# Softmax attention: fp16 halves of the probabilities turned by DMA, scores from row halves, outputs seven heads behind

**Profile.** The page is one execution under the profiler, slowest core; times in us unless marked ns, Lnnn a source line. Parts: engine busy times, 40 slices in busy tenths (PEclk is TensorE's granted clock), DMA queues, the critical chain, the costliest instruction groups (busy, mean ns, idle before and its releaser), DMA issues. The chain is left out here.

```text
span 2836.1 us, 65146 instructions
## 1 busy us (share of the span) xinstructions
PE 2209.7 (78%) x16651; PEld 1788.7 (63%) x16651; DVE 2273.0 (80%) x8251; ACT 1826.8 (64%) x4872; POOL 1424.3 (50%) x1384
## 2 busy tenths in 40 slices
PE   2329994773349992188759999999999999997787
PEld 2329884553239882156537777777777777775565
DVE  5428997875339995789769999999999999997897
ACT  3215552543225551456459999999999999996564
POOL 5755775006747775256414444444444444443555
PEclk9999997885569996599879999999999999998999
DMA  5134443302144444200023333333333333331000
GB/s 175 53 91 124 128 128 93 99 22 104 53 101 131 130 124 148 82 1 0 30 60 92 93 92 92 92 92 92 93 93 92 93 93 93 93 93 44 11 22 27
DMA packets 277442, 238.97 MB, mean 84 GB/s; under 512 B 35732, under 2 KB 262868, under 8 KB 276484
## 3 DMA queue, kind: packets, MB, share of 16 engines
q1 hardware_dynamic: 254644, 196.20, 26.4%
q0 software_dynamic: 17408, 35.82, 3.9%
q10 hardware_dynamic: 5200, 4.84, 0.5%
HBM read 59.31 MB, written 44.24 MB: 37 GB/s over the span
## 5 line engine op out<-in xcount | busy, mean ns | idle before, releaser
L2201 POOL TENSOR_TENSOR p_prob<-p_prob,p_inverse 128x512 f32<-128x512 f32 x512 | 532.3, 1040 | 663.1 <-DVE p_inverse L2029 663.1
L2120 ACT ACTIVATE p_prob<-p_neg,p_neg_max 128x256 f32<-128x256 f32 x1024 | 511.9, 509 | 10.7 <-DVE p_neg_max L2023 9.3
L2033 DVE SCALAR_TENSOR_TENSOR p_probT<-p_t_ps,p_probT 128x512 f16<-128x512 f32 x512 | 351.8, 687 | 66.1 <-ACT p_probT L2126 50.0
L2023 DVE CUSTOM_DVE_ANT_0 p_neg<-p_s_ps,top_bias 128x256 f32<-128x256 f32 x1024 | 390.3, 418 | 12.4 <-PE p_s_ps L2273 12.1
L1032 POOL DMA_INDIRECT results_by_token<-p_e_result,p_e_slot x288 | 283.8, 986 | 156.6 <-DVE p_e_result L975 80.1
L2126 ACT ACTIVATE p_probT<-p_t_ps 128x512 f16<-128x512 f32 x512 | 306.4, 598 | 20.1 <-issue 16.9
L2282 PE MATMUL p_t_ps<-top_ident,p_prob 128*128 128x128 f32 x2048 | 310.9, 274 | 1.1 <-POOL p_prob L2201 0.9
L718 POOL DMA_INDIRECT rows_by_expert<-p_r_z,p_r_target x256 | 247.4, 967 | 123.8 <-issue 103.5
L869 PE MATMUL p_e_o_ps<-p_w,p_e_hT 128*128 x2304 | 281.2, 275 | 0.4
L2227 PE MATMUL p_o_ps<-p_probT,p_val 128*128 128x256 f16 x1024 | 279.3, 273 | 1.5 <-DVE p_probT L2033 0.5
L2229 PE MATMUL p_o_ps<-p_probT,p_val 128*128 128x256 f16 x1024 | 279.1, 273 | 0.0
(11 more groups left out here) (281 smaller groups left out, 5718.4 us busy)
## 6 DMA issues: line engine op xcount, KB each, us to landing
p_k_stack<-p_qkT SPq DMA_DIRECT2D x512, 128.0 KB, 2.3
p_q_stack<-p_qkT SPq DMA_DIRECT2D x512, 64.0 KB
p_e_z<-rows_by_expert SPq DMA_DIRECT2D x144, 129.0 KB
p_e_affine<-p_affine SPq DMA_DIRECT2D x144, 128.0 KB, 2.0
p_got<-results_by_token SPq DMA_DIRECT2D x64, 256.0 KB, 2.8
p_e_b<-p_b SPq DMA_DIRECT2D x144, 64.0 KB
results_by_token<-p_e_result,p_e_slot POOLq DMA_INDIRECT x288
p_r_w<-in_w SPq DMA_DIRECT2D x2, 2048.0 KB, 10.5
```

What stands on the lines that cost most here:

```text
L2023: ins = v.tensor_tensor_reduce(neg[k % 2][:, t, :], s_ps[k % 2][:, t, :], bias[:, t, h, :], -1.0 / SCORE_SCALE, HUGE, ALU.add, ALU.min, ne ...
L2033: v.scalar_tensor_tensor(probT[k % 2][:, 1, :, :], t_ps[k % 2][:], PROB_SCALE, probT[k % 2][:, 0, :, :], ALU.mult, ALU.subtract).then_inc( ...
L2120: ins = act.activation(prob[k % PROBS][:, t, :], neg[k % 2][:, t, :], ACT.Exp, bias=neg_max[k % 2][:, t:t + 1], scale=-1.0, accum_out=tota ...
L2201: pool.tensor_tensor(prob[k % PROBS][:], prob[k % PROBS][:], inverse[k % PROBS][:].unsqueeze(2).to_broadcast([P, SEQ_TILES, SEQ]), ALU.mult)\
```

**Old kernel.**

| | before |
|---|---|
| median time of a launch | 2836.32 us |
| profiled execution, its own time | 2837.94 us |
| profiled execution, span of the core | 2836.1 us |
| granted TensorE clock, mean over the span | 0.914 |
| busy: PE, DVE, ACT, POOL | 2209.7, 2273.0, 1826.8, 1424.3 us |
| attention's steady stretch, by the busy slices of the span | about 1420 to 2550 us |

**Reference program.**

```python
q, k, v = (shape(hidden_states @ w) for w in (w_q, w_k, w_v))       # 16 heads of 64
scores = einsum('bhqd,bhkd->bhqk', q, k) + position_bias            # 256 x 256 for each head
attn = softmax(scores, axis=-1)
ctx = einsum('bhqk,bhkd->bhqd', attn, v)
return transpose(ctx, (0, 2, 1, 3)).reshape(B, S, 1024) @ w_o
x = x + _L1_attn_ref(_layernorm(x), ...)
```

**Patch.** The queries and keys are no longer stacked: scores are made by twelve matmuls of 64 rows for two heads, alternating between the upper and the lower row half, each half into its own PSUM bank (four banks in place of two). The fp32 probabilities are no longer turned by TensorE. They are scaled and split into fp16 halves as they lie: for even units GpSimd makes the high half and VectorE the low one, for odd units GpSimd normalises, ScalarE makes the high half and GpSimd the low one. SyncE then turns both halves of a unit, 128 x 1024 fp16, in one DMA transpose, into one of eight buffers. Outputs run seven units behind in place of two, and the projections of the values come one quad later than before.

```diff
-PROBS = 4
+PROBS = 8
+SCORES = 4
+TURNS = 8
+NEGS = 4
+OUTPUT_LAG = 7
...
-        q_stack = [m.sb(f"q_stack{b}", [P, QUAD, GN], F16) for b in range(2)]
-        k_stack = [m.sb(f"k_stack{b}", [P, 2, QUAD, GN], F16) for b in range(2)]
         val = [m.sb(f"val{b}", [P, 2, GT, QUAD * D], F16) for b in range(2)]
-        neg = [m.sb(f"neg{b}", [P, SEQ_TILES, SEQ]) for b in range(2)]
-        neg_max = [m.sb(f"neg_max{b}", [P, SEQ_TILES]) for b in range(2)]
+        neg = [m.sb(f"neg{b}", [P, SEQ_TILES, SEQ]) for b in range(NEGS)]
+        neg_max = [m.sb(f"neg_max{b}", [P, SEQ_TILES]) for b in range(NEGS)]
         prob = [m.sb(f"prob{b}", [P, SEQ_TILES, SEQ]) for b in range(PROBS)]
         total = [m.sb(f"total{b}", [P, SEQ_TILES]) for b in range(PROBS)]
         inverse = [m.sb(f"inverse{b}", [P, SEQ_TILES]) for b in range(PROBS)]
-        probT = [m.sb(f"probT{b}", [P, 2, SEQ_TILES, SEQ], F16) for b in range(2)]
+        parts = [m.sb(f"parts{b}", [P, 2, SEQ_TILES, SEQ], F16) for b in range(PROBS)]
+        probT = [m.sb(f"probT{b}", [P, 2, SEQ_TILES, SEQ_TILES, P], F16) for b in range(TURNS)]
+        scaled_inverse = [m.sb(f"scaled_inverse{b}", [P, SEQ_TILES]) for b in range(PROBS)]
         outT = [m.sb(f"outT{b}", [P, SEQ]) for b in range(GROUP_SEQS)]
 
-        s_ps = [m.ps(f"s_ps{b}", [P, SEQ_TILES, SEQ]) for b in range(2)]
-        t_ps = [m.ps(f"t_ps{b}", [P, SEQ_TILES, SEQ]) for b in range(2)]
+        s_ps = [m.ps(f"s_ps{b}", [P, SEQ_TILES, SEQ]) for b in range(SCORES)]
...
+            def turn_parts(i, k):
+
+                sp.wait_ge(part_low[k % 2], pair_use(i, k))
+                sp.sem_inc(carried, 1)
+                if not early(i, k, TURNS):
+                    sp.wait_ge(o_read, i * GROUP_UNITS + (k - TURNS + 1))
                     sp.sem_inc(carried, 1)
-                for pair in range(QUAD_PAIRS):
-                    sp.wait_ge(act_taken, g_ready(i, g, pair))
...
-            def keep_low_probT(i, k):
-                v.wait_ge(probT_high, i * GROUP_UNITS + (k + 1))
-                v.scalar_tensor_tensor(probT[k % 2][:, 1, :, :], t_ps[k % 2][:], PROB_SCALE, probT[k % 2][:, 0, :, :],
-                                       ALU.mult, ALU.subtract).then_inc(probT_low, 1)
+            def low_part(i, k):
+                v.wait_ge(part_high[0], pair_use(i, k))
+                for t in range(SEQ_TILES):
+                    ins = v.scalar_tensor_tensor(parts[k % PROBS][:, LOW, t, :], prob[k % PROBS][:, t, :],
+                                                 scaled_inverse[k % PROBS][:, t:t + 1], parts[k % PROBS][:, HIGH, t, :], ALU.mult, ALU.subtract)
+                ins.then_inc(part_low[0], 1)
...
+                    if k + 3 < GROUP_UNITS or ahead:
+                        biased_max(*unit_behind(i, k, 3))
+                    if has_slot(g, j // 2, ahead):
+                        (keep_low_second if j % 2 else keep_low_first)(*projection(i, g, j // 2))
+                    if k % 2 == 1:
+                        low_part(i, k - 1)
...
+            def high_part(i, k):
+                act.wait_ge(normalised, pair_use(i, k))
+                if not early(i, k, PROBS):
+                    act.wait_ge(turned[k % TURNS], 16 * turn_use(i, k - PROBS))
+                act.activation(parts[k % PROBS][:, HIGH, :, :], prob[k % PROBS][:], ACT.Copy).then_inc(part_high[1], 1)
+
             def exponent(i, k):
                 act.wait_ge(max_ready, i * GROUP_UNITS + (k + 1))
                 if not early(i, k, PROBS):
-                    act.wait_ge(turned, i * GROUP_UNITS + (k - PROBS + 1))
+                    act.wait_ge(part_low[k % 2], pair_use(i, k - PROBS))
                 for t in range(SEQ_TILES):
-                    ins = act.activation(prob[k % PROBS][:, t, :], neg[k % 2][:, t, :], ACT.Exp, bias=neg_max[k % 2][:, t:t + 1],
+                    ins = act.activation(prob[k % PROBS][:, t, :], neg[k % NEGS][:, t, :], ACT.Exp, bias=neg_max[k % NEGS][:, t:t + 1],
                                          scale=-1.0, accum_out=total[k % PROBS][:, t:t + 1])
                 ins.then_inc(exp_ready, 1)
-
-            def keep_high_probT(i, k):
...
         def _(pool):
+            def high_part(i, k):
+
+                pool.wait_ge(inverse_ready, i * GROUP_UNITS + (k + 1))
+                if not early(i, k, PROBS):
+                    pool.wait_ge(turned[k % TURNS], 16 * turn_use(i, k - PROBS))
+                pool.sem_inc(taken, 1)
+                pool.tensor_scalar(scaled_inverse[k % PROBS][:], inverse[k % PROBS][:], PROB_SCALE, None, ALU.mult)
+                for t in range(SEQ_TILES):
+                    ins = pool.tensor_scalar(parts[k % PROBS][:, HIGH, t, :], prob[k % PROBS][:, t, :], inverse[k % PROBS][:, t:t + 1],
+                                             PROB_SCALE, ALU.mult, ALU.mult)
+                ins.then_inc(part_high[0], 1)
+
             def normalise(i, k):
 
                 pool.wait_ge(inverse_ready, i * GROUP_UNITS + (k + 1))
-                pool.tensor_tensor(prob[k % PROBS][:], prob[k % PROBS][:],
-                                   inverse[k % PROBS][:].unsqueeze(2).to_broadcast([P, SEQ_TILES, SEQ]), ALU.mult)\
-                    .then_inc(prob_ready, 1)
+                pool.sem_inc(taken, 1)
+                for t in range(SEQ_TILES):
+                    ins = pool.tensor_scalar(prob[k % PROBS][:, t, :], prob[k % PROBS][:, t, :], inverse[k % PROBS][:, t:t + 1],
+                                             PROB_SCALE, ALU.mult, ALU.mult)
+                ins.then_inc(normalised, 1)
+
+            def low_part(i, k):
+
+                pool.wait_ge(part_high[1], pair_use(i, k))
+                pool.tensor_tensor(parts[k % PROBS][:, LOW, :, :], prob[k % PROBS][:], parts[k % PROBS][:, HIGH, :, :], ALU.subtract)\
+                    .then_inc(part_low[1], 1)
 
             def body(i, ahead):
-                for k in range(GROUP_UNITS):
+                for k in range(1, GROUP_UNITS, 2):
+                    normalise(i, k)
                     if k + 1 < GROUP_UNITS or ahead:
-                        normalise(*unit_behind(i, k, 1))
-
-            normalise(0, 0)
+                        high_part(*unit_behind(i, k, 1))
+                    before = unit_before(i, k, 2)
+                    if before:
+                        low_part(*before)
+
+            high_part(0, 0)
             body(0, True)
             loop_groups(pool, 1, GROUPS - 1, lambda i: body(i, True))
             body(GROUPS - 1, False)
+            low_part(GROUPS - 1, GROUP_UNITS - 1)
...
             def scores(i, k):
-                g, b, hd = quad_of(k), k % UNITS // QUAD, k % QUAD
-                pair = hd // 2
-                if b == 0 and hd % 2 == 0:
-                    for of in (Q, K):
-                        pe.wait_ge(moved[of][pair], (i * QUADS + (g + 1)) * 64)
-                if not early(i, k, 2):
-                    pe.wait_ge(max_ready, i * GROUP_UNITS + (k - 1))
+
+                g, b, pair = quad_of(k), k % UNITS // QUAD, k % QUAD // 2
+                if b == 0:
+                    pe.wait_ge(act_taken, first_number(i, g, pair))
+                    pe.wait_ge(v_taken, second_number(i, g, pair))
+                if not early(i, k, SCORES):
+                    pe.wait_ge(max_ready, i * GROUP_UNITS + (k + 2 - SCORES))
                 toks = slice(b * SEQ, (b + 1) * SEQ)
+                passes = ((HIGH, HIGH), (HIGH, LOW), (LOW, HIGH))
                 for t in range(SEQ_TILES):
                     rows = slice(b * SEQ + t * P, b * SEQ + (t + 1) * P)
-                    queries = q_stack[g % 2][:, hd, rows]
-                    pe.matmul(s_ps[k % 2][:, t, :], queries, k_stack[g % 2][:, HIGH, hd, toks], start=True, stop=False)
-                    ins = pe.matmul(s_ps[k % 2][:, t, :], queries, k_stack[g % 2][:, LOW, hd, toks], start=False, stop=True)
-                ins.then_inc(s_done, 1)
-
-            def turn_prob(i, k):
-                pe.wait_ge(prob_ready, i * GROUP_UNITS + (k + 1))
-                if not early(i, k, 2):
-                    pe.wait_ge(probT_low, i * GROUP_UNITS + (k - 1))
-                for t in range(SEQ_TILES):
-                    for c in range(SEQ_TILES):
-                        ins = pe.transpose(t_ps[k % 2][:, c, t * P:(t + 1) * P], prob[k % PROBS][:, t, c * P:(c + 1) * P], ident[:])
-                ins.then_inc(turned, 1)
+                    for n, (q_part, k_part) in enumerate(passes):
+                        for h in range(2):
+                            half = slice(h * D_HEAD, (h + 1) * D_HEAD)
+                            ins = pe.matmul(s_ps[(k + h) % SCORES][:, t, :], qkT[g % 2][half, q_part, Q, pair, rows],
+                                            qkT[g % 2][half, k_part, K, pair, toks], start=n == 0, stop=n + 1 == len(passes))
+                            if t + 1 == SEQ_TILES and n + 1 == len(passes):
+                                ins.then_inc(s_done[h], 1)
 
             def outputs(i, k):
```

(133 more changed lines are left out.)

53 lines of the change are left out of this document (22 added, 31 removed).

**Effect.** Change in run time: -3.8%.

The kernel after the change takes 2729.26 us (median of 8 runs, 2727.48 to 2731.79), against 2836.65 us for the kernel before (8 runs): a ratio of 0.962, with a 95% interval of 0.961 to 0.963.

What follows compares the result with a forecast made beforehand. TensorE bounds the attention before; afterwards TensorE or ScalarE sets a unit of 1.96 us. 0.26 us times 512 units is 133 us off, 2703 us; with the ends, 2705 us was predicted, between 2640 and 2880 us.

Steps and rivals of the forecast that it cites:

- one term mis-sized: VectorE in the attention: loses 0.69 us, gets about 0.70 us every second unit, so needs about 1.75 us a unit.
- TensorE bounds the attention before: Steady stretch of the attention: TensorE covered throughout the 2.22 us unit, its matmuls and transposes making 2.19 us.
- taking the transposes away sets it free: TensorE in the attention: the four transposes go, 0.43 us a unit, leaving a need of about 2.0 or 1.7 us.
- whether scores in 64-row matmuls would overlap: Attention scores on TensorE: one after the other they add 0.22 us, about 2.0 us a unit; overlapping halves, about 1.7.
- ScalarE would need 1.83 us: ScalarE in the attention: loses a 0.60 us copy, gets one back every second unit, about 1.83 us a unit.
- GpSimd at most 1.7 us: GpSimd in the attention: three passes for two units, each at most 1.04 us, with small scaling at most 1.7 us a unit.
- the unit would be 1.85 to 2.0 us: Attention's steady unit: falls from 2.22 us to 1.85 to 2.0 us, set by TensorE or ScalarE; 1.96 taken.
- a DMA transpose would take 1.1 us of the DMA engines a unit: Transposing probabilities: 262 KB a unit at some 230 GB/s takes 1.1 us, and the stacking transfers go.
- the way to a slower kernel: DMA transposes under half that rate, 2.6 us each, set the unit; about 3030 us; chance of slower overall 0.30.
- The ends: Start and end of the attention: filling and draining seven units costs a few us, the first stacking wait is saved.
- the range: Whole kernel's time: between 2640 and 2880 us, around a predicted 2705 us.
- the sign: Whole kernel: faster, chance 0.66; within 0.2% 0.04; slower 0.30.

**Why the prediction was right, with one term mis-sized.**

The main cause, shown: before the change TensorE had no gap in the attention, 2.22 us a unit (one head of one sequence). The fp32 transposes of the probabilities (0.43 us) went to the DMA engines and the scores got no dearer, so TensorE came down to about 1.75 us, an estimate from the spacing of its matmuls, and VectorE became the limit with a unit of 2.03 us. With five more matmuls a unit (0.55 us) put on TensorE and all else left as changed, the kernel took 2876.31 us against 2729.26 us; with VectorE's low part of the probabilities cut to 32 of 256 columns it took 2657.47 us.

TensorE's relief alone does not make the gain. ScalarE was busy 2.13 us a unit before and VectorE 2.07 us, so the unit could not have come to 2.03 us had the change not also taken a copy in every second unit from ScalarE (1.84 us after) and 0.08 us from VectorE. No run relieved TensorE alone.

- That TensorE bounds the attention before, and that taking the transposes away sets it free: right. The forecast left open whether scores in 64-row matmuls would overlap (1.7 us a unit for TensorE) or not (2.0 us). They do: twelve, for two units, start in six pairs 0.11 us apart and take 0.77 us to the next matmul, where eight of 128 rows at 0.11 us took 0.88 us before. With all of one row half before the other they took 1.00 us. About 0.2 us for every twelve, a tenth of a us a unit, goes in the wider steps ahead of the block and behind it.
- That ScalarE would need 1.83 us and GpSimd at most 1.7 us: right, 1.84 and 1.64 us were measured.
- That the unit would be 1.85 to 2.0 us, "set by TensorE or ScalarE": this step failed. VectorE sets it, at 98% busy, and it is 2.03 us. The forecast gave VectorE's low part 0.70 us for every second unit and so VectorE a need of 1.75 us; measured are 1.22 us for every second unit, and a busy time of 1.99 us. The term was taken from one 512-column instruction with a PSUM operand (687 ns). In its place stand two of 256 columns with both tensors in SBUF: 477 ns each when GpSimd's passes are cut to 32 columns, 648 ns with them whole; as the records of two overlap, a pair covers 0.87 us and 1.22 us. Cutting GpSimd's passes alone, VectorE's work untouched, brought the kernel to 2656.66 us and VectorE's busy time to 1.82 us a unit. So of the 0.26 us a unit by which the term was short (1.22 less 0.70, by two), some 0.17 us is contention with GpSimd, and the other 0.09 us is left to the other form of the work, two shorter instructions with a scalar operand and both tensors in SBUF; which of these costs it was not separated. GPSIMD Engine Reference, section 8 (Key points), of the Trainium skill says that GpSimd shares its SBUF interfaces with VectorE, in contention when a VectorE instruction has two SBUF inputs; the 648 against 477 ns agree.
- That a DMA transpose would take 1.1 us of the DMA engines a unit, and not bind: right. The DMA share is 0.59, which is 1.2 us of a unit of 2.03 us, and 133 GB/s at that share are 225 GB/s when busy, against 230 GB/s for the copies before. Each transpose held its issuing queue for 1.23 us, far from the 2.6 us that the forecast named as the way to a slower kernel. TensorE's weight loads waited for a transpose only 5.7 us of 600. Advanced Engine Details and Errata, section X-Bar Transpose (TRN2), of the Trainium skill expects 350 to 400 GB/s for such transposes; this case does not reach that, and the measurement decides. What more transposes would do was not tried.
- The ends, put at a few us dearer less the first wait for the stacked keys, some 2 us in all: the start gained 11 us and the longer ring gave about 6 us back, so they took 5 us off.

The unit was forecast at 1.96 us and came out at 2.03 us; that is 36 us over 512 units, more than the whole way of 24 us from 2705 to 2729 us, and the ends take some 7 us of it off again. The time lies in the range, and the sign was right; the engine named as the new limit was not, and that the time is so near is in part luck: the forecast knew no contention, and without it, in the kernel with GpSimd's passes cut, the unit was 1.88 us and not the 1.96 us forecast.

**What to carry to other kernels.**

When three engines are nearly full, relieving the fullest is worth only the gap to the next one (here 2.22 to 2.13 us), unless the change relieves that one too, and the gap must be worked out with the durations of the new instructions: a pass split in two, or moved from PSUM to SBUF operands, is another instruction with another cost. Before work goes to an idle GpSimd, ask what VectorE will be doing at that moment: two VectorE instructions went from 0.87 to 1.27 us under a one-input pass of GpSimd and to 1.87 us, for the most part under a two-input one. To find what a gain came from, put the load back on one engine only; that told more here than reordering its instructions.

**What the runs showed of the hardware that was not expected.**

- VectorE's scale-and-subtract from two SBUF tensors with a column of scalars: with GpSimd idle two of them take 0.41 us at 32 columns and 0.87 us at 256. That is, as an estimate from the two, 1.03 ns a column and about 0.17 us fixed for each instruction, so the larger part goes with the columns. VectorE's reciprocal of 128x2 elements has a mean of 150 ns.
- What the contention adds hardly depends on the width of VectorE's instruction: under GpSimd's one-input pass the pair took 0.79 us at 32 columns and 1.27 us at 256, which is 0.38 and 0.40 us more. Making VectorE's instruction narrow does not take the meeting away; making GpSimd's passes narrow, or moving the two apart in time, does.
- Contention hits both sides: GpSimd's normalising pass took 545 ns a piece when it fell on VectorE's low part and 483 ns in the kernel with TensorE filled up, where it did not. It also took 484 ns when VectorE's part was only 32 columns wide.
- 64-row matmuls of alternating row halves overlap, and also in runs of three (0.77 us for twelve in both), but less in runs of six (1.00 us). In runs of six, in the trace of the kernel with all of one half first, four of the twelve have started within 0.24 us (1900.635, 1900.755, 1900.864 and 1900.873 us). The last step of 0.01 us is too short for one half, so the second half starts ahead of three matmuls of the first that stand before it in the program.
- Going over from matmuls of 128 rows to matmuls of 64 rows and back widened the steps of TensorE's starts, from 0.22 to 0.31 us behind a 512-column matmul and from 0.11 to 0.21 us behind a 64-row one.
- A DMA transpose of 128 x 1024 fp16 within SBUF held the issuing queue for 1.23 us and landed 2.8 us after its issue (medians), as this answer on the tile of the parts shows (kernel after; duration in ns min/median/max, then first and last start):

```profile
L2002 SPq DMA_TRANSPOSE p_probT<-p_parts x296: 1230/1232/1293, 1699.3 to 2298.3; - x148
...
DMA to landing us min/median/max: 2.7/2.8/3.5
```
